# Part of the last pass's gathered rows made by TensorE from a table on the chip

## The edit

The walk over the groups becomes a class `Ring` with a size; the last pass uses 16 slots (`ys` has 8), the other passes 4 as before. Four consecutive groups make a batch. In the first three groups of a batch the fourth tile is no longer gathered, so 13 of a batch's 16 tiles are. For the three others TensorE picks the 16 node features from a table that stays on the chip: 128 partitions, 8 sets of 13 columns of 16 features, split in three bf16 parts (`nodes_1` sends the features to DRAM and back to lay it out, and GpSimd splits it). ScalarE copies the three tiles' node numbers, VectorE splits them into a code and a column, ScalarE puts the codes on diagonals, TensorE spreads them over the partitions, ScalarE copies them out, and VectorE compares them with the 8 sets into 0/1 masks. For each of the three tiles TensorE runs 24 matmuls (8 sets, 3 parts) of 208 columns into one PSUM region, VectorE picks the column (`weighted`), multiplies by edge weights that TensorE makes from the 8 attributes in fp32, and sums. The making of `owns` moves from VectorE to ScalarE, in two steps.

```diff
+class Ring:
...
+    def walk(self, eng, step, groups, hook=None, slot_of_hook=0, slices=0):
...
+        h_parts = whole.enter_context(nc.sbuf_tensor("h_parts", [P, 3, SETS, COLS, NS], BF16))
+        nodes_1(nc, sh, t1, w_msg, tab2_d, h2_d, h_parts)
         t2 = totals(sum2_d, NS, 2)
...
+        pass_2(nc, sh, tab2_d, h_parts, w_ea, sum2_d, t2)
         nodes_2(nc, sh, t2, w_lin_t, w_upd, w_out, out)
 
...
+            nc.gpsimd.memset(h_cols[:, :, :], 0.0).then_inc(h_zero, 1)
+            pool.wait_ge(h_in, 32)
+            part = lambda k: h_parts[:, k].rearrange("p s c f -> p c s f")
+            by_set = lambda t: t[:, :, :].rearrange("p (c s) f -> p c s f", s=SETS)
+            nc.gpsimd.tensor_copy(part(0), by_set(h_cols)).then_inc(h_split, 1)
+            pool.wait_ge(h_split, 1)
+            nc.gpsimd.tensor_tensor(by_set(h_rest), by_set(h_cols), part(0), ALU.subtract).then_inc(h_split, 1)
...
+            sp.wait_ge(h_ready, 1)
+            sp.dma_start(h_d.rearrange("(b l) f -> b l f", l=L), sh.h_sb[:, :, :]).then_inc(h_out, 16)
+            sp.wait_ge(h_out, 16)
+            sp.wait_ge(h_zero, 1)
+            sp.dma_start(h_cols[:, 0:N // P, :], h_d[0:N // P * P].rearrange("(c p) f -> p c f", p=P)).then_inc(h_in, 16)
+            sp.dma_start(h_cols[0:N % P, N // P, :], h_d[N // P * P:N]).then_inc(h_in, 16)
...
+RING2 = Ring(16)
+OFF = 3
+SETS = 8
+COLS = 13
...
+    Y = 8
...
+        away = sbp("away2", [P, 2, GROUP, P], F32)
+        owns = sbp("owns2", [P, 4, GROUP, P], F32)
...
+        mask = sbp("mask", [P, SETS, W], BF16)
...
+        ps_rows = ps[:, 2:4, :].rearrange("p b (j x) -> p (b j) x", x=256)[:, 0:OFF, 0:WIDE]
+        ps_w = ps[:, 4:6, :].rearrange("p b e -> p (b e)")[:, 0:OFF * 256]
+
+        def tiles(slot):
+            return GROUP - 1 if slot % 4 < OFF else GROUP
+
...
+                    pool.wait_ge(at_ready, count(n, 5))
+                    if exists(n, 5 - Y, G):
+                        pool.wait_ge(prod_ready, count(n, 5 - Y))
...
+                    for t in range(tiles(slot)):
...
+                    if exists(n, 5, G):
+                        act.wait_ge(codes_on_pe, batch(n, 5) + 1)
+                        if exists(n, 1, G):
+                            act.wait_ge(mask_ready, batch(n, 1) + 1)
+                        nc.scalar.activation(codes[:, :], ps_codes, ACT.Copy).then_inc(codes_ready, 1)
+                        if exists(n, 1, G):
+                            act.wait_ge(w_on_pe, batch(n, 1) + 1)
+                        nc.scalar.activation(ea_t[:, :], ps_ea, ACT.Copy).then_inc(ea_ready, 1)
+                if n[1] % 4 == 1 and exists(n, 7, G):
+                    act.wait_ge(code_ready, batch(n, 7) + 1)
...
+                    for j in range(OFF):
+                        last = nc.scalar.activation(diag[:, j, :], sh.ident[:, :], ACT.Copy,
+                                                    scale=code[:, turn(n, 7), 0, j:j + 1])
+                    last.then_inc(diag_ready, 1)
+                if exists(n, 0, G):
+                    act.wait_ge(comp_in[n[1]], used(n))
+                    for t in range(GROUP):
+                        last = nc.scalar.activation(away[:, n[1] % 2, t, :], sh.iota_p[:, :], ACT.Square,
+                                                    bias=comp[:, n[1], t, C_NLO:C_NLO + 1])
+                    last.then_inc(away_ready, 1)
...
+                    nc.scalar.activation(owns[:, n[1] % 4], away[:, n[1] % 2], ACT.Relu, bias=1.0, scale=-1.0)\
+                      .then_inc(owns_ready, 1)
...
+            def rows(n, ahead, j):
+
+                if j == 0:
+                    pe.wait_ge(mask_ready, batch(n, ahead) + 1)
+                    if exists(n, ahead - 4, G):
+                        pe.wait_ge(picked_ready, batch(n, ahead - 4) + 1)
+                for k in range(SETS):
+                    for part in range(3):
+                        last = nc.tensor.matmul(ps_rows[:, j, :], mask[:, k, j * P:(j + 1) * P],
+                                                tab[:, part, k].rearrange("p c f -> p (c f)"),
+                                                start=(k == 0 and part == 0), stop=(k == SETS - 1 and part == 2))
+                if j == OFF - 1:
+                    last.then_inc(rows_on_pe, 1)
+
             def step(n):
...
+                if exists(n, -2, G):
+                    slot = moved(n, -2)[1]
+                    pe.wait_ge(msg_ready, count(n, -2))
+                    pe.wait_ge(owns_ready, count(n, -2))
+                    if exists(n, -4, G):
+                        pe.wait_ge(sums_ready, count(n, -4))
                     for u in range(GU):
                         for j in range(UNIT):
                             t = u * UNIT + j
...
+                            last = nc.tensor.matmul(ps[:, 6 + slot % 2, u * NS:(u + 1) * NS], owns[:, slot % 4, t, :],
+                                                    msg[:, slot % 4, t, :], start=(j == 0), stop=(j == UNIT - 1))
                     last.then_inc(summed, 1)
...
+                if n[1] % 4 == 2 and exists(n, 6, G):
+                    pe.wait_ge(diag_ready, batch(n, 6) + 1)
+                    if exists(n, 2, G):
+                        pe.wait_ge(codes_ready, batch(n, 2) + 1)
+                        pe.wait_ge(ea_ready, batch(n, 2) + 1)
+                    for j in range(OFF):
+                        nc.tensor.matmul(ps_codes[:, j * P:(j + 1) * P], ones_h[:, :], diag[:, j, :], start=True, stop=True)
+                    nc.tensor.transpose(ps_ea, ea[:, :, :].rearrange("p j f -> p (j f)"), sh.ident[:, :])\
+                      .then_inc(codes_on_pe, 1)
+                j = (n[1] + 3) % 4
+                if j < OFF and exists(n, 3 - j, G):
+                    rows(n, 3 - j, j)
+                if j == 0 and exists(n, 3, G):
+                    pe.wait_ge(ea_ready, batch(n, 3) + 1)
+                    if exists(n, -1, G):
+                        pe.wait_ge(w_used, batch(n, -1) + 1)
+                    for j in range(OFF):
+                        last = nc.tensor.matmul(ps_w[:, j * 256:(j + 1) * 256], ea_t[:, :], w_blocks[:, j, :],
+                                                start=True, stop=True)
+                    last.then_inc(w_on_pe, 1)
...
+            def weighted(n):
+
+                done = batch(n, 0) + 1
+                nc.vector.tensor_tensor(col_is[:, :, :], columns[:, :].unsqueeze(1).to_broadcast([P, OFF, COLS]),
+                                        code[:, turn(n, 0), 1, :].unsqueeze(2).to_broadcast([P, OFF, COLS]),
+                                        ALU.is_equal).then_inc(col_ready, 1)
+                dve.wait_ge(rows_on_pe, done)
+                dve.wait_ge(col_ready, done)
+                nc.vector.tensor_tensor(picked[:, :, :, :], ps_rows.rearrange("p j (c f) -> p j f c", f=NS),
+                                        col_is[:, :, :].unsqueeze(2).to_broadcast([P, OFF, NS, COLS]), ALU.mult)\
+                  .then_inc(picked_ready, 1)
+                dve.wait_ge(picked_ready, done)
+                nc.vector.tensor_reduce(x_off[:, :, :], picked[:, :, :, :], AX.X, ALU.add).then_inc(x_ready, 1)
+                dve.wait_ge(x_ready, done)
+                dve.wait_ge(w_on_pe, done)
+                nc.vector.tensor_tensor(prod_off[:, :, :, :], ps_w.rearrange("p (j k i) -> p j k i", k=NS, i=NS),
+                                        x_off[:, :, :].unsqueeze(2).to_broadcast([P, OFF, NS, NS]), ALU.mult)\
+                  .then_inc(w_used, 1)
+                dve.wait_ge(w_used, done)
+                if exists(n, OFF - 1 - R, G):
+                    dve.wait_ge(msg_ready, count(n, OFF - 1 - R))
+                nc.vector.tensor_reduce(pre[:, batch_slots(n, 0), GROUP - 1, :], prod_off[:, :, :, :], AX.X, ALU.add)\
+                  .then_inc(off_ready, 1)
 
             def step(n):
...
+                if n[1] % 4 == 0 and exists(n, 0, G):
+                    weighted(n)
+                if exists(n, 0, G):
+                    slot, half, T = n[1], n[1] % 2, tiles(n[1])
+                    dve.wait_ge(ys_in[slot], used(n, 0, 16 * T))
+                    dve.wait_ge(comp_in[slot], used(n))
+                    nc.vector.tensor_tensor(prod[:, half, 0:T], ys[:, slot % Y, 0:T].rearrange("p t (h j) -> p t h j", j=8),
+                                            comp[:, slot, 0:T, C_EA8:C_EA8 + 8].unsqueeze(2).to_broadcast([P, T, NS, 8]),
+                                            ALU.mult).then_inc(prod_ready, 1)
+                    dve.wait_ge(prod_ready, count(n))
+                    if exists(n, -R, G):
+                        dve.wait_ge(msg_ready, count(n, -R))
+                    nc.vector.tensor_reduce(pre[:, slot, 0:T], prod[:, half, 0:T], AX.X, ALU.add).then_inc(pre_ready, 1)
+                if n[1] % 4 == 0 and exists(n, 8, G):
+                    done = batch(n, 8) + 1
+                    dve.wait_ge(dst_ready, done)
+                    if exists(n, 4, G):
```

(220 more changed lines are left out.)

57 lines of the change are left out of this document (22 added, 35 removed).

## What the kernel has to compute

```python
x_j = node_features[col]                     # 12,500 x 16; one row per edge
m = jnp.einsum('ei,ej,ijh->eh', x_j, edge_attr_e3nn, W_msg_tp) * norm_msg_tp   # 8 attributes per edge
m = jax.nn.silu(m)
m = m @ W_msg_lin * norm_lin
agg = jax.ops.segment_sum(m, row, num_segments=n_nodes)
```

## Baseline

| | before |
|---|---|
| median of 3 runs | 17177.94 us (17177.6 to 17191.55) |
| profiled execution, its own time | 17178.02 us |
| its span | 17176.3 us |
| PE busy in the span | 12448.1 us (72%) |
| DVE busy | 9673.0 us (56%) |
| ACT busy | 6589.2 us (38%) |
| POOL busy | 12332.6 us (72%) |
| DMA | 1181.77 MB, mean 69 GB/s |

### Its profile

One profiled execution on the slowest core, in us unless ns is written; L12 is line 12 of the kernel. 1 busy time (PEld: TensorE's weight loads), 2 busy tenths in 40 slices (PEclk: granted clock), 3 DMA queues, 4 the chain that ended last, 5 costly groups with the idle time before them and its releaser, 6 DMA issues. The chain is left out here.

```text
span 17176.3 us, 269115 instructions
## 1 busy us (share of the span) xinstructions
PE 12448.1 (72%) x65806; PEld 9267.9 (54%) x65806; DVE 9673.0 (56%) x19803; ACT 6589.2 (38%) x19555; POOL 12332.6 (72%) x12947
## 2 busy tenths in 40 slices
PE   5777777765689998998879999999973434434436
PEld 3555555554566666666656666766653333333333
DVE  7554444443566666666566666666654444444444
ACT  0222222222366666666556666666641111111110
POOL 2777777777677777777667777777747777777773
PEclk7555555555577767767767677677665555555555
DMA  1222222222233333333423233233242222222223
GB/s 44 80 84 86 87 86 87 85 87 84 59 59 77 76 59 77 77 59 77 73 48 63 54 62 63 53 63 63 53 58 64 74 64 74 74 64 74 74 64 44
DMA packets 1974493, 1181.77 MB, mean 69 GB/s; under 512 B 1666470, under 2 KB 1838968, under 8 KB 1967544
## 3 DMA queue, kind: packets, MB, share of 16 engines
q0 software_dynamic: 465072, 544.69, 15.3%
q1 hardware_dynamic: 1509292, 635.52, 15.3%
HBM read 787.19 MB, written 391.74 MB: 69 GB/s over the span
## 5 line engine op out<-in xcount | busy, mean ns | idle before, releaser
L1041 POOL DMA_INDIRECT xs_c<-table,at_c x6464 | 6101.0, 944 | 2137.5 <-issue 1864.9
L1118 PE MATMUL ps<-w_part_c,hid_c 97*128 97x320 bf16 x19392 | 4278.6, 392 | 574.3 <-DVE prod_c L1166 562.7
L1375 POOL DMA_INDIRECT ys<-table,at x3232 | 3071.2, 950 | 1141.7 <-issue 881.9
L642 POOL DMA_INDIRECT rec_sorted<-rec,to x3125 | 3032.4, 970 | 1045.3 <-issue 945.7
L1166 DVE TENSOR_TENSOR prod_c<-ps,xs_c 128x640 f32<-128x640 f32 x3232 | 2529.8, 820 | 1605.5 <-DMA xs_c<-table,at_c 1109.1
L1118 PEld LDWEIGHTS ps<-w_part_c,hid_c 97*128 97x128 bf16 x19392 | 2329.3, 125 | 1973.0 <-DVE prod_c L1166 637.6
L1418 PE MATMUL ps<-msg,owns 128*128 128x16 f32 x6464 | 1468.7, 368 | 2393.2 <-ACT sums_sb L1402 2351.5
L1418 PEld LDWEIGHTS ps<-msg,owns 128*128 128x128 f32 x6464 | 1400.6, 320 | 2477.3 <-ACT sums_sb L1402 1252.7
L1174 DVE TENSOR_REDUCE msg_c<-prod_c 128x40 f32<-128x640 f32 (+1 forms) x3232 | 2481.3, 810 | 0.0
L1130 PEld LDWEIGHTS ps<-msg_c,owns_c 128*128 128x128 f32 x12928 | 2193.3, 251 | 456.2 <-DVE msg_c L1181 227.2
L1130 PE MATMUL ps<-msg_c,owns_c 128*128 128x29 f32 (+1 forms) x12928 | 2125.1, 307 | 196.2 <-DVE msg_c L1181 129.5
(11 more groups left out here) (233 smaller groups left out, 10964.7 us busy)
## 6 DMA issues: line engine op xcount, KB each, us to landing
recs_c<-rec_sorted SPq DMA_DIRECT2D x1616, 170.0 KB
xs_c<-table,at_c POOLq DMA_INDIRECT x6464
in<-in_ea SPq DMA_DIRECT2D x125, 600.0 KB
ys<-table,at POOLq DMA_INDIRECT x3232
rec_sorted<-rec,to POOLq DMA_INDIRECT x3125
part<-sums SPq DMA_DIRECT2D x48, 1024.0 KB, 5.1
sums<-sums_c SPq DMA_DIRECT2D x808, 58.0 KB
part<-sums SPq DMA_DIRECT2D x48, 928.0 KB
```

Of the source, the lines that this page charges most:

```text
L642: nc.gpsimd.indirect_dma_start(out=rec_rows, out_offset=bass.IndirectOffsetOnAxis(ap=to[:, s, k:k + 1], axis=0), in_=rec[:, s, k, :], in_o ...
L1041: nc.gpsimd.indirect_dma_start(out=xs[:, slot, t, :], out_offset=None, in_=tab_d, in_offset=bass.IndirectOffsetOnAxis(ap=at[:, slot, t:t + ...
L1118: last = nc.tensor.matmul(ps[:, 2 + t, 0:320], hid[:, n[1] % 2, t, part // 2, :], w_part[:, part, :], start=(part == 0), stop=(part == 2))
L1375: nc.gpsimd.indirect_dma_start(out=ys[:, slot, t, :], out_offset=None, in_=tab_d, in_offset=bass.IndirectOffsetOnAxis(ap=at[:, slot, t:t + ...
```

## Forecast, written ahead of the run

A VectorE-TensorE series was taken to bound the last pass: 8 plus 14 us makes 22 a batch against 20.0, +404 us over 202 batches, plus a guessed 40 us, giving 17,600 us (16,800 to 18,400).

## On the chip

New time over old: 1.0078, so slower.

The changed kernel took 17310.85 us (median of 4 runs, 17308.08 to 17323.23) against 17178.42 us before (17177.6 to 17191.55): a ratio of 1.0078, 95% interval 1.0063 to 1.0093. In the profiled execution (17323.23 us, span 17321.3 us) the lines that answer to those of before are these.

The account below looks back on a forecast made before the run.

Parts of the forecast that it names:

- that series: Last pass: VectorE compares the next masks behind its weighting, TensorE's rows need them, the next weighting needs the rows; parts add.
- the saving: Last pass: GpSimd issues 13 of 16 gathers, 16.25 us a batch for 20.0, saving 3.75 us a batch, 758 us.
- 22 us a batch against 20.0: Last pass: about 8 us on VectorE plus 14 on TensorE against four groups' gathers; times 202 batches, +404 us.
- VectorE's part: Weighting, product and sum, codes, gaps and eight mask compares of a batch in series on VectorE: about 8 us.
- the four multiplies and reductions: VectorE's weighting: two multiplies and two reductions of 624 and 768 elements, at 0.81 us per 640, about 3.5 us.
- codes and gaps: The remainder of VectorE's time per batch, making codes and pauses between instructions: 1 us.
- TensorE's part: Row matmuls, two groups' sums, edge weights and codes: about 15 us near clock 0.7, 20 at 0.50, 10.5 at full.
- the sums of two groups: TensorE's summing matmuls for two groups per batch: 1.9 us each at clock 0.50, 1.4 near 0.7.
- guessed 40 us: Outside the batches: a guess for splitting the table and filling the longer pipeline.
- the outcome "same": Whole kernel: neither faster nor slower, chance 0.05, against 0.32 for faster and 0.63 for slower.
- The mixed clock: TensorE in the last pass: it idles several microseconds and fp32 work stays at 0.50, so its time is about 14 us.
- The forecast's way to a faster kernel: Last pass: dense matmuls hold full clock, masks cost 1.7 us; 17.5 us a batch, 505 us less, about 16,710 us; faster 0.32.

## Review

### Why the forecast was right in direction and wrong in size

The main cause of the outcome is a series that the change closes between two engines. VectorE compared a batch's masks only behind its weighting of the batch before, TensorE made rows only from those masks, and the next weighting needs the rows. A batch of four groups therefore takes VectorE's 7.1 us plus TensorE's 13.5 us, 20.56 us in the mean, where 16 gathers had taken 20.18 us. The three gathers saved per batch, some 760 us in all, so became waiting time of GpSimd, and 202 batches of 0.38 us more are 77 of the 145 us by which the profiled execution grew. That it is the series and not the load of an engine is shown by three runs. With the masks compared ahead of the weighting into a second buffer, and nothing else changed, the kernel took 16649.5 us (before: 17205.4 in the same rounds) instead of 17310.9 (before: 17178.4), and a batch 17.02 us. With eight more compares ahead of the masks a batch took 22.24 us; with the same eight while VectorE waits for the rows, 20.63 us.

Point by point:

- The forecast named that series, and that it would beat the saving. Right.
- It summed the series to 22 us a batch against 20.0. This is the step that failed: 20.56 against 20.18, so +0.38 us and not +2.0, 77 us over 202 batches and not 404. Both terms were too long. VectorE's part was put at 8 us and took 7.1: the four multiplies and reductions were right (0.81, 0.80, 0.96 and 0.95 us for 3.5 forecast), the product and sum too (1.1), but the eight compares took 2.0 us (1.7 to 4 had been allowed) and codes and gaps 0.5 where 1 was put.
- TensorE's part was put at 14 us, from 15 near a clock of 0.7, and took 13.3 in one batch of the trace, 13.5 in the mean. The 72 row matmuls, 24 for each tile, took 9.9 us (3.68, 3.95 and 2.30) for 10 forecast; but the sums of two groups took 1.06 and 0.98 us where 1.4 each was put, and edge weights and codes 2.2 us for 2.5. (These durations overlap at their ends, so they add up to more than 13.3.) The two parts were too long by 0.9 and 0.5 us, and the 16 gathers were put 0.2 us too short. Such errors are small beside 22 us, but they stood against a difference of 0.38 us, and so the size was missed fivefold.
- That the kernel came out slower was in part luck. The series was longer than the 16 gathers by 0.38 us in 20. With the longer pipeline alone, all 16 gathers kept and nothing made from the table, the kernel took 17312.9 us against 17205.4 before, 108 us more: as large a loss as that of the whole change, 132 us, if one allows for the 27 us by which the time before differs between the two sets of runs. The forecast had put only a guessed 40 us there. A change of 0.8% also lies near the outcome "same", to which the forecast gave 0.05.
- The mixed clock was right. The windows of the changed kernel's batch show it, from the end of VectorE's part on (columns: length, busy time of TensorE, its weight loads, VectorE, ScalarE, GpSimd, granted clock, DMA share, GB/s):

```profile
15017.50:15019.90 2.40, 0.01 (x1) 0.01 (x1) 2.37 (x13) 1.98 (x8) 0.65 (x1) 0.50 0.22 55
15019.90:15023.50 3.60, 3.60 (x25) 3.07 (x25) 3.32 (x7) 3.60 (x15) 1.40 (x1) 0.61 0.09 17
15023.50:15026.10 2.60, 2.60 (x19) 2.15 (x19) 0.04 (x1) 0.02 (x1) 1.91 (x2) 1.00 0.27 61
15026.10:15030.00 3.90, 3.90 (x29) 3.45 (x27) 0.00 (x0) 3.57 (x14) 2.87 (x3) 0.56 0.31 71
15030.80:15033.10 2.30, 2.30 (x28) 2.30 (x28) 0.00 (x0) 0.87 (x3) 1.69 (x3) 1.00 0.29 69
```

  In the last 2.4 us of TensorE's wait for the masks the clock stands at 0.50 (1.2 GHz), and the first 24 row matmuls take 3.68 us; the last 24, at 1.00 (2.4 GHz), take 2.30. So the series also slows its own longer part: with the masks ahead, the 72 row matmuls took 8.7 us a batch (507.9 us over 4205 of them), against 10.0 (488.8 us over 3527). One of the three sets of 24 stayed slow there too, with 4.1 us. The forecast's way to a faster kernel, full clock throughout and 17.5 us a batch (its own terms, 7.3 and 10.5 us, add up to 17.8), did not come about: one set in three ran at full clock. The Trainium skill, "TensorE: Matmul & The Clock Gate", section "HAM oscillation — how this bites in real kernels", tells that a wait between bursts of matmuls lets the clock fall to half rate, so that each burst starts slowly; this trace agrees, with 3.68 us behind a wait of 5.5 us against 2.30 later, but the second set is as slow (3.95 us at 0.56) with no such wait ahead of it.
- A guessed 40 us lay outside the batches. Of the 145 us by which the profiled execution grew, 68 lie there: 25 in the filling and the end of the pass, 43 ahead of it. From the last gather on, the pass took 60.2 us where it had taken 14.5; three rounds of the totals, which a loop of 16 groups a body puts behind the last rows, stand in that stretch. The pipeline alone, with all gathers kept, made the pass 58 us longer. Of the 43 us ahead of the pass, 38 lie in a convolution whose code is the same, and why is open.

### What to carry to other kernels

When work is moved from a bound engine to others, draw the cycle of waits through the buffers of the new path and add up its parts before adding up each engine's load: here every engine was under 77% busy in the pass, and the cycle still took as long as the 16 gathers that it was to shorten. Look for the edge of the cycle that is only an order of instructions on one engine; a second buffer and eight compares moved ahead of the weighting turned 0.8% slower into 3.2% faster. Where a forecast is a small difference of two long sums, give the direction less trust and the size a wide range.

### What the runs showed of the hardware that was not expected

- Eight compares of 384 16-bit elements took 2.0 us, 0.25 each, where four compares of 128 fp32 elements had taken 0.86 us, 0.21 each: three times the elements for a sixth more time. The Trainium skill, "VectorE: DVE Perf Modes", section "⚠️ The TRN2 errata — SBUF-src ops pay a fixed extra latency per instruction", gives a fixed term of about 150 cycles at 0.96 GHz beside the elements over the mode's factor; with the factor 4 (150 + 96 cycles) an estimate from it is 256 ns, and the trace agrees with 250.
- TensorE's clock fell while the engine was busy: from 1.00 to 0.56 between 15023.5 and 15030 us in the changed kernel, behind edge weights, sums and codes that ran without a pause of more than a few tenths of a microsecond. The 24 row matmuls that came next took 3.95 us, more than the 24 that had come straight from the wait; over 201 batches the means are 3.95 and 3.75 us.
